# Attention over feature fields: float32r triples on whole arrays against fp32 products on 64x64 parts

## The chip, the cores and the metric

The kernel runs on all eight cores of one Trainium2 chip; each core has its own 256 rows of the batch of 2048. The metric is the device time of the slowest core, in microseconds, as the median of several runs. The profile is one execution, read on its slowest core.

## What is computed

The program takes 13 numbers and 26 categories per sample, turns each of these 39 fields into a vector of 64, runs three layers of self-attention over the fields, and ends in one logit and a sigmoid.

```python
B, NUM_NUM, NUM_CAT, VOCAB = (2048, 13, 26, 1250)
E, L, H = (64, 3, 2)
F, D = NUM_NUM + NUM_CAT, E // H
def _interact(x, wq, wk, wv, wo, wres):
    Q, K, V = [(x @ w.T).reshape(b, f, H, D) for w in (wq, wk, wv)]
    scores = jnp.einsum('bqhd,bkhd->bhqk', Q, K) / jnp.sqrt(jnp.float32(D))
    attn = jax.nn.softmax(scores, axis=-1)
    out = jnp.einsum('bhqk,bkhd->bqhd', attn, V).reshape(b, f, e)
    return out @ wo.T + x @ wres.T
num_emb = num_features[:, :, None] * W_num[None] + b_num[None]
cat_emb = cat_tables[jnp.arange(NUM_CAT), cat_features]
x = jnp.concatenate([num_emb, cat_emb], axis=1)
for l in range(L):
    x = _interact(x, W_Q[l], W_K[l], W_V[l], W_O[l], W_Res[l])
y = sigmoid(x.reshape(B, -1) @ W_final.T + b_final)
```

All of it is fp32. The query weights are multiplied into the key weights ahead of the loop, the output weights into the value weights, and the last layer's values and residual are multiplied with the final weights (`worth`, `skip`), so that layer 2 needs no mix.

## The kernel before

**Tiles.** A group is T=2 times J=3 samples: the two `t` lie on the two halves of the 128 partitions (64 features each), the three `j` side by side in the free dimension, each with F=39 fields (TOK=117 columns). A chunk is G=2 groups; a core has 22 chunks, of which the last holds one group. Every tile of a layer covers one chunk.

**One layer of one chunk.** Tokens `x` come into PSUM by TensorE's transposes of the gathered rows (`turn`, L358, layer 0) or as residual sums in `ps_y` (layers 1 and 2). ScalarE takes them three ways: a float32r copy `x_hi` (`take_high`, L610), and, after VectorE has made the rest `x_lo` (`low_part`, L779), two half copies into a tile that is zero elsewhere, `x_diag` (`take_halves`, L613); for the last layer also `x_end` for GpSimd (L646). Keys, values, worth and the residual are each three float32r products that share one result, high by high, low by high, high by low (L377, L390, L405, L411, L435). Scores are fp32 products of `x_diag` with the keys (L425): the zeros keep the two `t` apart, so one product of 128 rows gives 78 rows of queries (QROWS, both `t`). VectorE takes maxima and subtracts them, once for each group (L763, L770); ScalarE takes the exponential (L678); VectorE sums, inverts and multiplies (L745 to L761). TensorE turns the probabilities (L417), ScalarE spreads them with a mask of the three samples (`spread`, L668), and `mix_values` (L440) adds probabilities times values to the residual in `ps_y`: for each of two groups and two heads one fp32 product of 64 columns for each `t`, into that `t`'s half of the partitions.

**Order.** Each engine has its own list, written out by hand. All of them go through the same steps: step `i` does layer 0 of chunk `i`, layer 1 of chunk `i-1`, layer 2 of chunk `i-2` and the end of chunks `i-3` and `i-4`, and turns the tokens of chunk `i+1` (`chunks_at`, L204). Semaphores count chunks; every function waits for its inputs, and TensorE also for the last reader of the PSUM area that it writes. There is one area each for the scores of all layers (`ps_s`), the keys (`ps_key`), the turned probabilities (`ps_t`), the values (`ps_val`) and the worth (`ps_worth`), and one for the sums of each layer (`ps_y0`, `ps_y1`). The lists of a step stand at L500 to L586 (TensorE), L700 to L737 (ScalarE), L871 to L907 (VectorE) and L338 to L349 (GpSimd).

**GpSimd** gathers the table rows by indirect transfers, two thirds of the categories for each chunk (`gather_main`, L233) and the last third for two chunks at once (`gather_rest`, L242). A gather waits for TensorE's count of turned chunks `x_turned` (L236, L244). GpSimd also makes the number fields (L264, L273) and the two products of the end (L281, L291).

**Ahead of the loop** VectorE makes row indices out of the categories (L820 to L828); TensorE moves them to the partitions where the gathers want them, with matrices of zeros and ones (L462 to L473), and multiplies the weights (L455 to L494); ScalarE and VectorE split the weights into float32r parts (L688 to L698, L856 to L869). The first `turn` (L485) waits for the gathers and for `tok_num`. At the end two pairs of products add up the logits (L589 to L596), and VectorE, with one exponential of ScalarE, makes the sigmoid.

## Time and profile before

| | |
|---|---|
| median of 3 runs | 271.89 us (271.49 to 272.19) |
| the profiled execution's own time | 271.56 us |
| its span on the slowest core (7) | 269.7 us |
| spans of the eight cores | 268.5 to 269.7 us |
| busy: TensorE, its weight loads | 249.4 us, 233.6 us |
| busy: VectorE, ScalarE, GpSimd | 220.1 us, 225.1 us, 135.8 us |

The span goes from the first to the last instruction of the core; the device time has what lies around it as well. PE is TensorE's matmuls, PEld its weight loads, DVE VectorE, ACT ScalarE, POOL GpSimd. A matmul's record covers its way through the array, so the records of successive matmuls overlap; the work of one is read from start to start. An fp32 product stands in the trace as two MATMUL records with a weight load each, a float32r product as one. ScalarE's and VectorE's records overlap a little too where an instruction doesn't depend on the one before it.

### The profile page before, as it was taken

The numbers are of one execution on the slowest core, as the hardware profiler recorded it, in microseconds if no ns is written. First come the engines' busy times: TensorE is split into PE (matmuls) and PEld (weight loads), VectorE is DVE, ScalarE is ACT, GpSimd is POOL, SyncE is SP. The second block draws the span as 40 slices with busy tenths as digits, with TensorE's granted clock in tenths as the row PEclk, the third lists the DMA queues.
The fourth block names the chain that finished last, engine by engine and source line by source line (L and its number), as shares of the span: only waits on it lengthen the run. The fifth ranks groups of instructions, "written<-read, shape, count | busy, mean of one in ns | idle before, by whom it ended". The sixth has DMA issues, their size and how long they took to land.

```text
span 269.7 us, 7158 instructions; the slowest of 8 cores (268.5 to 269.7 us)
## 1 busy us (share of the span) xinstructions
PE 249.4 (92%) x2657; PEld 233.6 (87%) x2657; DVE 220.1 (82%) x626; ACT 225.1 (83%) x556; POOL 135.8 (50%) x172
## 2 busy tenths in 40 slices
PE   3677999999999999999999999999999999999951
PEld 3566889999999999999999999999999999998841
DVE  6634477888998898898988988998899889898772
ACT  1224589999999999999999999999999999999850
POOL 6788712084473663743835736538447364112220
PEclk9999999999999999999999999999999999999995
DMA  3000100000000000000000000000000000000000
GB/s 72 15 13 17 22 5 6 4 8 6 14 8 8 14 5 10 11 7 11 8 8 14 5 10 12 6 10 9 9 14 8 6 14 0 4 0 4 0 2 0
DMA packets 3012, 2.71 MB, mean 10 GB/s; under 512 B 1850, under 2 KB 1992, under 8 KB 2978
## 3 DMA queue, kind: packets, MB, share of 16 engines
q0 software_dynamic: 2112, 1.77, 3.4%
q8 instruction: 22, 0.36, 0.5%
q10 hardware_dynamic: 249, 0.20, 0.5%
q1 hardware_dynamic: 617, 0.28, 0.4%
q14 instruction: 12, 0.10, 0.1%
HBM read 2.24 MB, written 0.00 MB: 8 GB/s over the span
## 4 chain that ended last, share of the span: by engine, by line
PE 83%; DVE 5%; ACT 4%; POOL 3%; issue 2%; DMA 1%; POOLq 0%; DVEq 0%
PE ps_s L430 20%; PE ps_y L445 15%; PE ps_val L380 10%; PE ps_t L421 8%; PE ps_y L380 6%; PE ps_key L398 6%; PE ps_key L402 5%; PE ps_key L399 5%; PE ps_worth L380 5%; ACT mix L673 2%; DMA key_in<-in_w_key 1%; DVE den L748 1%; ACT probs L681 1%; DVE probs L759 1%; POOL tok_main L237 1%
## 5 line engine op out<-in xcount | busy, mean ns | idle before, releaser
L297 POOL TENSOR_TENSOR gain<-probs,worth 78x468 f32<-78x468 f32 (+1 forms) x22 | 30.3, 1378 | 99.7 <-ACT worth L601 99.7
L430 PE MATMUL ps_s<-keys,x_diag 128*78 128x78 f32 x774 | 66.8, 236 | 2.3 <-issue 1.7
L673 ACT ACTIVATE mix<-ps_t,same 117x312 f32<-117x312 f32 (+1 forms) x132 | 60.4, 513 | 7.4 <-PE ps_t L421 5.8
L430 PEld LDWEIGHTS ps_s<-keys,x_diag 128*78 128x78 f32 x774 | 62.4, 153 | 3.5 <-issue 2.7
L766 DVE TENSOR_REDUCE top<-ps_s 78x6 f32<-78x234 f32 x129 | 45.5, 392 | 17.5 <-PE ps_s L430 16.3
L237 POOL DMA_INDIRECT tok_main<-in_tables,row_main x44 | 45.2, 1028 | 10.3 <-issue 8.4
L748 DVE TENSOR_REDUCE den<-probs 78x12 f32<-78x468 f32 (+1 forms) x66 | 41.0, 623 | 9.6 <-ACT probs L681 7.2
L681 ACT ACTIVATE probs<-probs 78x468 f32<-78x468 f32 (+1 forms) x66 | 38.4, 584 | 12.3 <-DVE probs L773 11.8
L445 PE MATMUL ps_y<-mix,vals 117*64 117x117 f32 x688 | 45.0, 272 | 1.2 <-ACT mix L673 1.0
L773 DVE TENSOR_TENSOR probs<-ps_s,top 78x234 f32<-78x234 f32 x129 | 45.0, 388 | 0.1
L398 PE MATMUL ps_key<-x_hi,key_hi 128*128 128x234 f32 (+1 forms) x132 | 42.0, 318 | 0.5 <-ACT x_hi L601 0.5
L445 PEld LDWEIGHTS ps_y<-mix,vals 117*64 117x64 f32 x688 | 35.2, 137 | 7.1 <-issue 1.9
L601 ACT ACTIVATE keys<-ps_key 128x468 f32<-128x468 f32 (+1 forms) x66 | 36.8, 557 | 2.0 <-issue 0.5
L402 PE MATMUL ps_key<-x_lo,key_hi 128*128 128x234 f32 (+1 forms) x132 | 36.9, 280 | 0.0
L399 PE MATMUL ps_key<-x_hi,key_lo 128*128 128x234 f32 (+1 forms) x132 | 36.9, 279 | 0.0
L601 ACT ACTIVATE x_diag<-ps_y 64x234 f32<-64x234 f32 (+1 forms) x88 | 31.7, 360 | 1.0 <-DVE x_lo L787 0.5
L759 DVE TENSOR_TENSOR probs<-probs,inv 78x468 f32<-78x468 f32 (+1 forms) x44 | 27.8, 632 | 0.8
L421 PE MATMUL ps_t<-ident,probs 78*117 78x78 f32 x172 | 25.9, 273 | 2.4 <-DVE probs L759 2.4
L421 PEld LDWEIGHTS ps_t<-ident,probs 78*117 78x117 f32 x172 | 21.5, 184 | 6.2 <-issue 4.5
L398 PEld LDWEIGHTS ps_key<-x_hi,key_hi 128*128 128x128 f32 x132 | 25.9, 196 | 0.7 <-issue 0.6
L402 PEld LDWEIGHTS ps_key<-x_lo,key_hi 128*128 128x128 f32 x132 | 25.9, 196 | 0.0
L380 PE MATMUL ps_val<-val_hi,x_hi 128*117 128x256 f32 x86 | 25.9, 301 | 0.0
(119 smaller groups left out, 517.7 us busy)
## 6 DMA issues: line engine op xcount, KB each, us to landing
tok_main<-in_tables,row_main POOLq DMA_INDIRECT x44
tok_rest<-in_tables,row_rest POOLq DMA_INDIRECT x22
key_in<-in_w_key ACTq DMA_DIRECT2D x1, 144.0 KB, 3.3
val_in<-in_w_val SPq DMA_DIRECT2D x1, 144.0 KB, 3.3
res_w<-in_wres_t SPq DMA_DIRECT2D x2, 32.0 KB, 2.7
num_in<-in_num ACTq DMA_DIRECT2D x1, 52.4 KB
fin_in<-in_w_fin SPq DMA_DIRECT2D x1, 41.8 KB
cat_sb<-in_cat SPq DMA_DIRECT2D x1, 27.1 KB
```

The source lines that it names most:

```text
L237: pool.indirect_dma_start(out=tok_main[:, c, t, :], out_offset=None, in_=tab_rows, in_offset=bass.IndirectOffsetOnAxis(ap=row_main[:, c, t ...
L380: last = nc.tensor.matmul(out, w_parts[w], x_parts[x], start=(k == 0), stop=(stop and k == 2), skip_group_check=True)
L398: nc.tensor.matmul(to, w_high, high, start=True, stop=False, skip_group_check=True)
L399: nc.tensor.matmul(to, w_low, high, start=False, stop=False, skip_group_check=True)
L402: last = nc.tensor.matmul(to, w_high, low, start=False, stop=True, skip_group_check=True)
L421: last = nc.tensor.transpose(ps_t[0:TOK, k:k + QROWS], probs[n][:, g, h, :, :].rearrange("p j k -> p (j k)"), ident[0:QROWS, 0:QROWS])
L430: last = nc.tensor.matmul(ps_s[0:QROWS, k:k + H * F], x_diag[n][:, g, j, :, :].rearrange("p t q -> p (t q)"), keys[n][:, g, j, :, :].rearr ...
L445: last = nc.tensor.matmul(ps_y[n][E * t:E * (t + 1), g * TOK:(g + 1) * TOK], vals[n][:, g, t, h, :], mix[n][:, g * H + h, :, t, :], start= ...
L601: return nc.scalar.activation(to, of, ACT.Copy)
L673: last = nc.scalar.activation(mix[n][:, 0:k, j, :, :].rearrange("p n t q -> p n (t q)"), mix_t[:, 0:k, 0:QROWS], ACT.Copy, scale=same[0:TO ...
L766: nc.vector.tensor_reduce(top[n][:, g].rearrange("p j h -> p (j h)"), ps_s[0:QROWS, g * J * H * F:(g + 1) * J * H * F].rearrange("p (r k) ...
L773: last = nc.vector.tensor_tensor(probs[n][:, g].rearrange("p h j k -> p j h k"), ps_s[0:QROWS, g * J * H * F:(g + 1) * J * H * F].rearrang ...
```

## The change

It is described as: values and turns as 64x64 products, phases ordered by shape of pieces; gathers follow GpSimd's own order without waits for TensorE. The float32r parts go: keys, values, worth, residual, scores and the turning of the probabilities become plain fp32 products of at most 64 rows and 64 columns of the array, one for each `t` (rows of the array) and, where the result has more than 64 partitions or two groups, for each half of the result's partitions. Groups lie on partitions now (group 0 from partition 0, group 1 from partition 64; QROWS is 103) and the two `t` in the free dimension, for scores, probabilities, sums and worth. With that go `x_hi`, `x_lo`, `x_diag` and `x_end`: ScalarE makes one copy `x`, in two buffers. Maxima and subtractions are one instruction for a chunk. `ps_val` holds values of both layers and the worth, in two banks; `ps_y` is one bank for both layers and shares it with one group's turned probabilities. The order of each step is new on all engines. The main indices are placed before they are clamped; `place_main` and `place_rest` become windows of one tile. The output leaves in two transfers. The functions `gather_main` and `gather_rest` are not in the diff; their calls are, in GpSimd's list.

```diff
-QROWS = T * F
+HALF = P // G
+QROWS = HALF + F
...
+        x = [sb(f"x{n}", [P, 2, G, TOK]) for n in range(L)]
+        probs = [[sb(f"probs{n}", [QROWS, T, H, J, F])] for n in range(L - 1)]
+        probs.append([sb(f"probs{L - 1}_{k}", [QROWS, T, H, J, F]) for k in range(2)])
+        ps_key, ps_x = bank("ps_key"), bank("ps_x")
+        ps_ty = ctx.enter_context(nc.psum_tensor("ps_ty", [P, G, 512], F32))
+        ps_y = ps_ty[:, 1, :]
+        ps_s = ctx.enter_context(nc.psum_tensor("ps_s", [P, T, 512], F32))
+        ps_val = ctx.enter_context(nc.psum_tensor("ps_val", [P, T, 512], F32))
...
+        TILES = ((0, HALF), (HALF, TOK))
...
                     gather_next(i, 0)
                     if ahead2:
                         multiply_numbers(ahead2)
                         add_bias(ahead2)
+                    if past2 is not None:
+                        multiply_skip(past2)
                     gather_next(i, 1)
-                    if past2 is not None:
-                        multiply_skip(past2)
+                    if past3 is not None:
+                        multiply_worth(past3)
                     gather_next(i, 2)
-                    if past2 is not None:
-                        multiply_worth(past2)
...
                 def project_keys(n, c):
                     for h in range(H):
+                        for t in range(T):
+                            half = slice(E * t, E * (t + 1))
+                            last = nc.tensor.matmul(ps_key[half, h * G * TOK:h * G * TOK + groups_in(c) * TOK],
+                                                    key_w[half, n, h, :], tokens_of(n, c)[half],
...
                 def project_values(n, c):
                     for g in range(groups_in(c)):
+                        for t in range(T):
+                            for first, end in TILES:
+                                last = nc.tensor.matmul(ps_val[first:end, t, g * H * E:(g + 1) * H * E], x[n][half, c % 2, g, first:end],
+                                                        val_w[half, n, :, :].rearrange("p h e -> p (h e)"),
...
                 def project_worth(c):
                     for h in range(H):
+                        for g in range(groups_in(c)):
+                            for t in range(T):
+                                last = nc.tensor.matmul(ps_val[HALF * g:HALF * g + F, t, h * TOK:(h + 1) * TOK], out_w[half, h, :],
+                                                        x[last_l][half, c % 2, g, :], start=True, stop=True, skip_group_check=True)
...
                 def turn_probs(n, c):
+                    for t in range(T):
                         for h in range(H):
+                            for g in range(groups_in(c)):
+                                rows = slice(HALF * g, HALF * g + F)
+                                for first, end in TILES:
+                                    last = nc.tensor.matmul(ps_ty[first:end, g, k:k + F],
+                                                            probs[n][0][rows, t, h, :, :].rearrange("p j k -> p (j k)")[:, first:end],
+                                                            ident[rows, rows], start=(g == 0), stop=True, skip_group_check=True)
...
                 def score(n, c):
+                    for j in range(J):
+                        for g in range(groups_in(c)):
+                            for t in range(T):
+                                to = ps_s[HALF * g:HALF * g + F, t, 0:H * TOK].rearrange("p (h j k) -> p h j k", h=H, j=J)
+                                last = nc.tensor.matmul(to[:, :, j, :],
+                                                        x[n][half, c % 2, g, j * F:(j + 1) * F],
+                                                        keys[n][half, g, j, :, :],
...
                 def skip_into(n, c):
+                    for t in range(T):
+                        last = nc.tensor.matmul(ps_y[half, 0:groups_in(c) * TOK], res_w[half, n, :], tokens_of(n, c)[half],
+                                                start=True, stop=False, skip_group_check=True)
+                    last.then_inc(r_done[n], 1)
...
+                def take_y(n, c):
+                    act.wait_ge(y_done[n], c + 1)
+                    if n + 1 == last_l and c >= 2:
+                        act.wait_ge(skip_ready, c - 1)
+                    copy(tokens_of(n + 1, c), ps_y[:, 0:groups_in(c) * TOK]).then_inc(x_ready[n + 1], 1)
...
                 def maxima(n, c):
+                    rows = rows_in(c)
                     dve.wait_ge(s_done[n], c + 1)
+                    nc.vector.tensor_reduce(top[n][0:rows].rearrange("p t h j -> p t (h j)"),
+                                            ps_s[0:rows, :, 0:J * H * F].rearrange("p t (r k) -> p t r k", k=F),
+                                            AX, ALU.max).then_inc(top_ready[n], 1)
...
+                for a in (halves, pairs, partial, partial_skip, ps_s):
+                    last = nc.vector.memset(a[:], 0.0)
```

The new order of a step, with `this` = i, `p1` = i-1 and so on, and the wait that each TensorE function has for its PSUM area or its input where it is a new one:

```
TensorE: worth(p3)  skip_into(1,p2) [ps_y copied: x_ready of the mix before]  score(0,this) [sub_ready of score 2 before]
         turn_probs(1,p2)  values(0,this) [worth copied]  keys(1,p1)  turn(i+1)  mix(1,p2)  score(1,p1)
         skip_into(0,this) [ps_y copied]  keys(2,p2)  turn_probs(0,this)  values(1,p1)  keys(0,i+1)  score(2,p2)  mix(0,this)
ScalarE: y(0,p1)  worth(p3)  exp(2,p3)  spread(1,p2)  exp(0,this)  keys(1,p1)  y(1,p2)  values(0,this)  x(i+1)
         keys(2,p2)  spread(0,this) 1 of 3  exp(1,p1)  spread(0,this) 2 and 3  values(1,p1)  keys(0,i+1)
VectorE: max, subtract(0,this)  head logits, means, sum(p4)  sums, invert, probabilities(0,this)  max, subtract(1,p1)
         sums, invert(2,p3)  skip logits(p2)  sums, invert, probabilities(1,p1)  max, subtract(2,p2)
GpSimd:  gather  numbers(i+2)  skip(p2)  gather  worth(p3)  gather
```

## Rows read from the trace of the kernel before

**Rows 1.** Four steps: length; busy PE, PEld, DVE, ACT, POOL (instructions); clock; DMA.

```profile
121.36:164.04 42.68, 42.68 (x484) 40.39 (x483) 38.34 (x109) 40.73 (x102) 24.03 (x28) 1.00 0.05 9
```

**Rows 2.** Who waited for whom: us in total, times, longest.

```profile
POOL gain L297 <- ACT worth L601: 99.7, 22, 8.2
PE ps_key L459 <- DMA key_in<-in_w_key: 4.2, 1, 4.2
```

**Rows 3.** Timeline of TensorE: first scores of chunks 0, 1, 2, 21; first turn.

```profile
14.39 0.40 PE L369 MATMUL ps_x<-ident,tok_main 104*128 104x104 f32 x1 [2.94 <-POOL tok_num L278]
...
18.80 1.85 PE L430 MATMUL ps_s<-keys,x_diag 128*78 128x78 f32 x12 [0.70 <-issue]
...
28.65 1.88 PE L430 MATMUL ps_s<-keys,x_diag 128*78 128x78 f32 x12
...
38.61 1.00 PE L430 MATMUL ps_s<-keys,x_diag 128*78 128x78 f32 x12
...
241.57 0.58 PE L430 MATMUL ps_s<-keys,x_diag 128*78 128x78 f32 x6
```

**Rows 4.** Timeline of TensorE in one steady step: start, length, pieces.

```profile
140.17 0.54 PE L421 MATMUL ps_t<-ident,probs 78*117 78x78 f32 x4
140.51 0.35 PE L380 MATMUL ps_val<-val_hi,x_hi 128*117 128x256 f32 x1
...
141.62 1.00 PE L430 MATMUL ps_s<-keys,x_diag 128*78 128x78 f32 x12
142.42 0.35 PE L398 MATMUL ps_key<-x_hi,key_hi 128*128 128x234 f32 x1
...
142.95 0.27 PE L399 MATMUL ps_key<-x_hi,key_lo 128*128 128x234 f32 x1
143.06 0.27 PE L402 MATMUL ps_key<-x_lo,key_hi 128*128 128x234 f32 x1
143.26 1.02 PE L445 MATMUL ps_y<-mix,vals 117*64 117x117 f32 x16
```

**Rows 5.** Timeline of TensorE, cut to 143.25:143.30; then 4.1:6.3.

```profile
143.26 0.32 PE L445 MATMUL ps_y<-mix,vals 117*64 117x117 f32 x2
...
4.68 0.47 PE L459 MATMUL ps_t<-key_in 32*128 32x64 f32 x1
4.89 0.42 PE L459 MATMUL ps_key<-key_in 32*128 32x64 f32 x1
```

**Rows 6.** Groups of instructions by form: busy us, mean ns, idle before.

```profile
L766 DVE TENSOR_REDUCE top<-ps_s 78x6 f32<-78x234 f32 x129 | 45.5, 392 | 17.5 <-PE ps_s L430 16.3
L748 DVE TENSOR_REDUCE den<-probs 78x12 f32<-78x468 f32 x63 | 40.0, 634 | 9.5 <-ACT probs L681 7.2 <-issue 1.3
...
L601 ACT ACTIVATE x_diag<-ps_y 64x234 f32<-64x234 f32 x84 | 30.7, 365 | 1.0 <-DVE x_lo L787 0.5
L297 POOL TENSOR_TENSOR gain<-probs,worth 78x468 f32<-78x468 f32 x21 | 29.7, 1413 | 97.9 <-ACT worth L601 97.9
...
L787 DVE TENSOR_TENSOR x_lo<-ps_y,x_hi 128x234 fp32r<-128x234 f32 x42 | 16.9, 402 | 5.9 <-issue 4.6 <-ACT x_hi L601 1.2
...
L753 DVE RECIPROCAL inv<-den 78x12 f32<-78x12 f32 x63 | 13.9, 221 | 1.5
```

**Rows 7.** Timeline, 249.2:249.8: VectorE's end releases TensorE.

```profile
248.73 0.64 DVE L759 TENSOR_TENSOR probs<-probs,inv 78x468 f32<-78x468 f32 x1
...
249.52 0.50 PE L421 MATMUL ps_t<-ident,probs 78*117 78x78 f32 x3 [0.43 <-DVE probs L759]
```

**Rows 8.** Timeline of ScalarE in a steady step.

```profile
151.76 0.52 ACT L673 ACTIVATE mix<-ps_t,same 117x312 f32<-117x312 f32 x1
...
152.64 0.93 ACT L673 ACTIVATE mix<-ps_t,same 117x312 f32<-117x312 f32 x2
```

**Rows 9.** Timeline of the tail: one group of the last chunk on VectorE and GpSimd.

```profile
255.54 0.39 DVE L748 TENSOR_REDUCE den<-probs 78x6 f32<-78x234 f32 x1
...
263.02 0.64 POOL L297 TENSOR_TENSOR gain<-probs,worth 78x234 f32<-78x234 f32 x1 [1.81 <-ACT worth L601]
```

553 lines of the change are left out of this document (231 added, 322 removed).

## The prediction

> **What bounds the kernel now.** I read the busy times by stretch first. In four steady steps, 42.68 us, TensorE is busy for all 42.68, ScalarE for 40.73, VectorE for 38.34, GpSimd for 24.03 [rows 1]: 10.67, 10.18, 9.58 and 6.0 a step. Then the waits: the longest is GpSimd's for `worth`, 99.7 us of rest; TensorE's longest in the whole run is 4.2 us, at the start [rows 2]. So a step lasts as long as TensorE's instructions, with ScalarE half a microsecond behind it. The first scores of chunks 0, 1, 2 and 21 start at 18.80, 28.65, 38.61 and 241.57 [rows 3]. The run is thus a start of 38.61 us, 19 steps of 10.68 us (202.96), and a tail of 28.13. Span 269.70, and the profiled run's own time is 271.56, so 1.86 lies around the span. The median of the three runs, 271.89, is 0.33 above it.
>
> **TensorE, piece by piece.** I call one MATMUL a piece; an fp32 product is two pieces, a float32r product one, but the old code takes three of those for one result. Prices are from start to start. Twelve score pieces of 78 columns take 141.62 to 142.42, 0.067 each. A float32r piece of 234 columns takes 0.11 (142.95 to 143.06) [rows 4]. In `mix_values` two products write different halves of the partitions: their first pieces start together (x2 at 143.26, 0.32 long for both [rows 5]), and all eight pairs last 1.02 [rows 4]: (1.02-0.32)/7 makes a slot of 0.10 for two pieces of 117 columns. Alone, 117 columns at the score's price would be 0.10 each: the two run side by side at no loss. Products from different strips of the rows do so as well: `ps_t`, which stands behind all six pieces of `ps_key` in the program, starts at 4.68, before `ps_key`'s fourth at 4.89, and the two alternate from there [rows 5].
>
> The new code makes every product but `mix_values` and the token turns from 64x64 parts. No row shows four parts at once; I take it that they run as the pairs do, because rows show both directions of the split, and keep the other end, two at a time, for a rival. Slots of one part, after the score's price (0.86 ns a column): 0.067 for 78 columns, 0.10 for 117, 0.11 for 128, 0.20 for 234. A turned piece has 39 columns, but 64 of stationary data; four old turns with 117 of it go from 140.17 to 140.51 [rows 4], 0.085 each; 64/117 of that is 0.047, and I take 0.057. A step then is: keys 3x4 slots of 0.20, 2.40; values 2x4 of 0.11, 0.88; worth 4 of 0.10, 0.40; scores 3x6 of 0.067, 1.21; turns 2x8 of 0.057, 0.91; skips 2x2 of 0.20, 0.80; mixes 2x8 of 0.10, 1.60; tokens 0.27; sum 8.47. To this come changes of shape: into and out of the mix the first piece follows after 0.20 (143.06 to 143.26) instead of 0.11, and is itself late by 0.05; five changes a step at 0.15 make 0.75. TensorE's own work: **9.2 us instead of 10.67**.
>
> **ScalarE** loses the six half copies (0.365 each [rows 6]) and `x_end`, a copy of the same length: 2.56 less what overlaps: about 7.7 of 10.18. **VectorE** loses three `x_lo` (0.40 each, some 0.33 without overlap) and has three maxima and three subtractions of 468 elements in place of six and six of 234. A reduce of 468 costs 0.634 against two of 234 at 0.392, of which 0.31 is pitch [rows 6], so the merge itself gains next to nothing, and the subtraction now waits for the whole maximum. **GpSimd** keeps its work; its gathers keep their waits for `x_turned` in the diff, though the change is described otherwise. TensorE never waits for a gather in a step [rows 2], so I count zero either way; with that cover gone, its turn would wait.
>
> **The waits that come.** With the operand copies gone, the hand-offs decide. `ps_s`, one area for three layers' scores, stays: the last subtraction of a step ends, score 0 of the next can start 0.15 later (VectorE's end at 249.37 to TensorE's start at 249.52 [rows 7]), its six slots and the last piece's own 0.23 follow, and the maximum starts: 0.15+0.36+0.27=0.78 of rest, since nothing stands between `subtract(2)` and `maxima(0)` on VectorE. From `maxima(0)` to the end of `subtract(2)` VectorE does: maximum and subtraction, 0.64 each less 0.04 by overlap and wait, 3x1.24; head logits, means and sum, 0.63, 0.17 and 0.15, less 0.02, 0.93; sums, inverse, probabilities, 0.63, 0.22 and 0.64 [rows 6, 7] with 0.01 to the next, 2x1.50; sums and inverse 0.83 (less overlap); skip logits 0.32; end 0.07: 8.87. `sums(0)` also waits some 0.25, because `exponentials(0)` now stands behind three spreads on ScalarE. **VectorE's round: 9.9 us.**
>
> The other round goes through TensorE and ScalarE. `ps_y` is one bank now: `skip_into(1)` waits until ScalarE has copied the residual sums of the mix before it, and everything on TensorE queues behind it. From score 0: 0.41 score, 0.46 turn, 0.44 values, 0.80 keys, 0.50 tokens and change of shape (spread 1 is done in that time), 1.05 mix to its result, 0.47 copy, 0.40 skip, 0.80 keys, 0.67 turn to its result, 1.83 spread, exponential, two spreads on ScalarE (these four go from 151.76 to 153.57 [rows 8]), 0.10 hand-off, 1.05 mix, 0.47 copy, 0.40 skip: **9.85 us**. Two rounds of one length, and TensorE has 0.7 us of rest in each. I take a step of 9.95: 19x(10.68-9.95) = **13.9 us gained**; bounds 9.2 (no hand-off shows) and 10.9 (each of ten hand-offs costs 0.1 more).
>
> **Start and tail.** The main indices are clamped behind the placing product, and the float32r parts are no longer made; but four wider memsets, 1024 columns of `ps_s` among them, stand before the rest's indices on VectorE. The old first turn waits for `tok_num` until 14.39, behind the gathers that need these indices [rows 3]. I take 1.3 off for the start and 0.6 for each of two opening steps, whose chain loses `x_lo` and a half copy: **2.5 gained**; bounds 4 gained, 1 lost (twelve score pieces last 1.85 and 1.88 at 18.80 and 28.65 and 1.00 from 38.61 on, the two levels of TensorE's clock, and it could rise later where TensorE works less densely). The tail loses: groups lie on partitions now, so the last chunk with one group has as long rows as any other. Its maximum, subtraction, exponential, sums and probabilities take 0.39 each in the old form and 0.63 in the new, its `gain` 0.64 and 1.41, its head reduce 0.39 and 0.63 [rows 9, 6]: 14 instructions at 0.24, 0.78 and 0.24 make 4.4, less 0.5 for what goes; **4 lost**, bounds 2 and 6. The output in two transfers instead of one starts in parallel: 0.1.
>
> Sum, against the profiled execution: 271.56-13.9-2.5+4.0+0.1 = 259.3; with the 0.33 to the median 259.6. **Forecast 260 us**, its own range 252 to 268.
>
> **Rivals.** *Two at a time (slower).* The two pieces of an fp32 product go to the same part of the array. If the second must start before the next product's first may, only two parts run at once: per step keys 2.40 as before, values 1.76, worth 0.80, scores 2.41, turns 1.82, skips 0.80, mixes 1.60, tokens 0.27, changes 0.75: 12.6 instead of 10.68, 19x1.9=36 lost, **310 us**. It decides from the point where TensorE's step passes 10.68, at 2.8 parts at once (5.82 of the 10.68 does not share, 13.6 would). Against it: rows 5, where `ps_t` overtakes `ps_key`, and where two first pieces start together. For it: no row has four. The Trainium skill, TensorE: Matmul & The Clock Gate, Part 3, says that matmuls start and end strictly in program order, which would give just this 310; the overtaking row speaks against it, and I give it 0.13.
> *Hand-offs eat the gain (no change).* With steps of 10.4 to 10.9 from ten hand-offs of 0.05 to 0.1 more than taken, **268 to 278 us**. For it: two rounds tie at 9.9, so any slip shows. 0.20.
> *No hand-off shows (faster still).* TensorE's 9.2 sets the step: 19x1.48=28 gained, **245 us**. Against it: VectorE's order leaves nothing to do between `subtract(2)` and `maxima(0)`. 0.12.
> *Not what it says.* The gathers' waits are unchanged in the diff; as shown, that is worth zero, and has no time of its own.
>
> **How the numbers follow.** Forecast 0.55, hand-offs 0.20, two at a time 0.13, none shows 0.12. A measurement of this kernel tells about 0.3% from no change, 271.1 to 272.7. Faster: 0.55+0.12+0.05 of the hand-off case (268 to 271) = 0.72; same 0.05; slower 0.13+0.10=0.23. The range leaves out two at a time and the far half of the fastest case: 248 to 280.
>
> **What would show it.** Right: score groups of 24 pieces in some 0.4 us of starts, four pieces starting within hundredths; steady steps of 9.9 to 10; VectorE resting about 0.7 before `top` once a step, TensorE resting before `ps_y` skips and mixes; a tail from chunk 21's first score of 32 us. Wrong: score pieces 0.034 or more apart (two at a time), rest of VectorE under 0.3 a step (none shows), or a start longer than 38.6 because the clock rises late.

## The result, and the profile after

The change makes the kernel slower: **304.8 us** (304.05 to 316.05 in 4 runs) against 271.9, a ratio of 1.120 with a 95% interval of 1.1175 to 1.1227. The forecast was 260, its range 248 to 280. The run of 316.05 was a slow one, with two cores of the longer die at 309 and 314 us, and the ratio leaves it out. The page of the kernel after, read on its slowest core:

```profile
span 302.9 us, 12404 instructions; the slowest of 8 cores (262.9 to 302.9 us)
...
PE 246.1 (81%) x5457; PEld 190.6 (63%) x5457; DVE 198.2 (65%) x432; ACT 178.9 (59%) x398; POOL 137.5 (45%) x166
...
PEclk9999998999999999999999999999999999999655
...
PE 49%; DVE 24%; ACT 11%; another core or an unknown queue 7%; issue 5%; DMA 1%; POOL 0%; DVEq 0%; ACTq 0%
...
L665 ACT ACTIVATE mix<-ps_ty,same 117x312 f32<-117x312 f32 (+1 forms) x132 | 60.7, 515 | 30.5 <-PE ps_ty L420 27.0
...
L744 DVE TENSOR_REDUCE top<-ps_s 103x12 f32<-103x468 f32 (+1 forms) x66 | 42.3, 641 | 53.2 <-PE ps_s L432 30.0
...
L626 ACT ACTIVATE x<-ps_ty 128x234 f32<-128x234 f32 (+1 forms) x44 | 15.9, 362 | 29.5 <-PE ps_ty L451 29.5
```

The durations of the instructions are as forecast: a maximum of 468 elements takes 0.641. What has grown is the rest ahead of them. VectorE's maxima, ScalarE's spreads and its copies of the mix rest 53, 30 and 30 us for TensorE, and still TensorE is busy for only 81% of the span. Everybody waits for TensorE, and TensorE waits for everybody. And 7% of the chain goes to a releaser that the profile can't name.

The span line holds the lead: 262.9 to 302.9 on eight cores that do the same work. The view of the cores:

```profile
core 1: 302.9 us, clock 0.962
...
core 4: 262.9 us, clock 0.966
...
die 0 (median of its cores): 302.0 us, clock 0.965
die 1 (median of its cores): 264.0 us, clock 0.966
```

One die runs the new kernel in 264, the other in 302, at the same granted clock. The eight cores of the kernel before lie within 1.2 us of each other. So there are two results here, and the rest of this part sets core 4 against core 1. Forty microseconds of steady steps on both (busy PE, PEld, DVE, ACT, POOL with their instructions; clock; DMA share, GB/s; core 1 first):

```profile
120.00:160.00 40.00, 35.17 (x821) 27.21 (x816) 28.19 (x60) 27.24 (x61) 22.33 (x25) 1.00 0.05 10
...
120.00:160.00 40.00, 38.37 (x1002) 30.32 (x990) 34.05 (x72) 31.99 (x72) 23.99 (x28) 1.00 0.06 11
```

Core 4 gets through 1002 pieces in the time in which core 1 gets through 821, at full clock on both. From the first maximum of a chunk to that of the next is 10.02 us on cores 4 to 7 and 11.9 to 12.1 on cores 0 to 3; it was 10.68. The same place of a step, in the timeline, first on core 4:

```profile
123.24 0.57 PE L432 MATMUL ps_s<-keys,x 64*39 64x78 f32 x20
...
123.86 1.02 POOL L247 DMA_INDIRECT tok_main<-in_tables,row_main  x1 [0.18 <-issue]
...
124.21 0.65 DVE L737 TENSOR_TENSOR probs<-probs,inv 103x468 f32<-103x468 f32 x1
...
124.77 0.63 DVE L744 TENSOR_REDUCE top<-ps_s 103x12 f32<-103x468 f32 x1
...
125.16 0.61 PE L408 MATMUL ps_val<-x,out_w 64*39 64x117 f32 x16
...
126.23 0.62 PE L432 MATMUL ps_s<-keys,x 64*39 64x78 f32 x24
...
126.64 0.58 PE L420 MATMUL ps_ty<-ident,probs 39*64 39x39 f32 x28
...
126.91 0.65 DVE L744 TENSOR_REDUCE top<-ps_s 103x12 f32<-103x468 f32 x1 [0.82 <-PE ps_s L432]
```

and on core 1:

```profile
121.38 0.71 PE L432 MATMUL ps_s<-keys,x 64*39 64x78 f32 x20
...
121.53 1.02 POOL L247 DMA_INDIRECT tok_main<-in_tables,row_main  x1 [0.18 <-issue]
...
122.60 0.65 DVE L737 TENSOR_TENSOR probs<-probs,inv 103x468 f32<-103x468 f32 x1
122.60 1.02 PE L451 MATMUL ps_ty<-mix,vals 117*64 117x117 f32 x16 [0.51 <-ACT mix L665]
...
122.82 1.28 POOL L247 DMA_INDIRECT tok_main<-in_tables,row_main  x1 [0.27 <-issue]
...
123.56 0.59 PE L408 MATMUL ps_val<-x,out_w 64*39 64x117 f32 x11
...
124.40 0.43 PE L408 MATMUL ps_val<-x,out_w 64*39 64x117 f32 x5 [0.25 <-issue]
...
124.46 0.65 DVE L744 TENSOR_REDUCE top<-ps_s 103x12 f32<-103x468 f32 x1 [1.22 <-remote]
...
124.62 0.37 ACT L626 ACTIVATE x<-ps_ty 128x234 f32<-128x234 f32 x1 [1.22 <-PE ps_ty L451]
```

On core 4 the maximum follows the probabilities without rest. On core 1 the last score piece ends at 122.09 and the probabilities end at 123.25, yet the maximum starts at 124.46: 1.22 us of rest behind work that is over, and the mix's copy waits as long for a mix that ended at 123.63. TensorE then stops inside a run of 16 pieces (11 of them, then 0.25 of "issue", then 5). The trace also keeps the events of the semaphores. Set beside the ends of TensorE's pieces, these are all increments of this stretch that come over 0.1 us late on core 1, with the gathers:

```text
gather starts            121.53, 122.82                131.15
increment      last piece ends    it comes    late
scores 2            122.09         124.44     2.35
mix 0               123.63         124.60     0.97
turn 0              131.87         132.64     0.77
```

The work is done and its semaphore isn't told. Over the whole run on cores 0 to 3, of 217 increments that were due 0.4 to 1.2 us after a gather's start 212 are late. Nearly all of them belong to three groups of a step: the scores of layer 2, and the turn and the mix of layer 0. Most come 1.4 to 1.8 us after a gather's start, and one that is held into the next gather, as the scores here, waits for that too. On cores 4 to 7 none of those is late, and in the kernel before none of some 400 due in that window on its eight cores. Elsewhere nearly all increments follow the modelled ends within 0.01 to 0.07 us; an exception is the scores of layer 2 on cores 4 to 7, 0.21 late (0.06 in the run without gathers below). The Trainium skill, Perfetto Trace Analysis, Tensor Engine Instruction, says that the reported end of a matmul is an estimate, and that the semaphore update is pushed after it, when PSUM has acknowledged; this trace agrees, and shows how far the two can part: 2.25 to 2.40 us for these scores in the steady steps, and up to 3.75 us (core 3, the turn of chunk 2, over which three gathers run).

### The profile page after: what moved, and what is told of

Read it like the earlier page. It is cut to its first block, busy times and chain, and to the rows that moved or that the text cites. A ratio compares the mean times of both kernels' runs of the same rounds, so it can differ in the third digit from the quotient of the medians.

```text
span 302.9 us, 12404 instructions; the slowest of 8 cores (262.9 to 302.9 us)
## 1 busy us (share of the span) xinstructions
PE 246.1 (81%) x5457; PEld 190.6 (63%) x5457; DVE 198.2 (65%) x432; ACT 178.9 (59%) x398; POOL 137.5 (45%) x166
## 4 chain that ended last, share of the span: by engine, by line
PE 49%; DVE 24%; ACT 11%; another core or an unknown queue 7%; issue 5%; DMA 1%; POOL 0%; DVEq 0%; ACTq 0%
PE ps_key L386 10%; PE ps_ty L420 10%; PE ps_ty L451 9%; PE ps_s L432 8%; ACT mix L665 6%; DVE den L725 5%; DVE probs L751 5%; DVE top L744 5%; DVE probs L737 5%; PE ps_ty L442 4%; ACT probs L674 4%; PE ps_val L397 3%; DVE inv L731 2%; PE ps_x L373 2%
## 5 line engine op out<-in xcount | busy, mean ns | idle before, releaser
L665 ACT ACTIVATE mix<-ps_ty,same 117x312 f32<-117x312 f32 (+1 forms) x132 | 60.7, 515 | 30.5 <-PE ps_ty L420 27.0
L744 DVE TENSOR_REDUCE top<-ps_s 103x12 f32<-103x468 f32 (+1 forms) x66 | 42.3, 641 | 53.2 <-PE ps_s L432 30.0
L386 PE MATMUL ps_key<-x,key_w 64*64 64x234 f32 (+1 forms) x528 | 68.5, 364 | 1.0 <-ACT x L626 0.9
L451 PE MATMUL ps_ty<-mix,vals 117*64 117x117 f32 x688 | 45.9, 274 | 17.4 <-ACT mix L665 17.2
L725 DVE TENSOR_REDUCE den<-probs 103x12 f32<-103x468 f32 x66 | 42.0, 636 | 23.9 <-ACT probs L674 23.9
L432 PE MATMUL ps_s<-keys,x 64*39 64x78 f32 x1548 | 50.6, 238 | 8.0 <-DVE probs L751 4.4
L386 PEld LDWEIGHTS ps_key<-x,key_w 64*64 64x64 f32 x528 | 43.0, 137 | 7.0 <-issue 2.5
L674 ACT ACTIVATE probs<-probs 103x468 f32<-103x468 f32 (+1 forms) x66 | 38.9, 589 | 13.9 <-DVE probs L751 9.9
L751 DVE TENSOR_TENSOR probs<-ps_s,top 103x468 f32<-103x468 f32 (+1 forms) x66 | 42.6, 645 | 2.3
L397 PE MATMUL ps_val<-val_w,x 64*53 64x128 f32 (+1 forms) x688 | 39.8, 284 | 2.6 <-issue 0.6
```

The source lines that it names most:

```text
L386: last = nc.tensor.matmul(ps_key[half, h * G * TOK:h * G * TOK + groups_in(c) * TOK], key_w[half, n, h, :], tokens_of(n, c)[half], start=T ...
L397: last = nc.tensor.matmul(ps_val[first:end, t, g * H * E:(g + 1) * H * E], x[n][half, c % 2, g, first:end], val_w[half, n, :, :].rearrange ...
L432: last = nc.tensor.matmul(to[:, :, j, :], x[n][half, c % 2, g, j * F:(j + 1) * F], keys[n][half, g, j, :, :], start=True, stop=True, skip_ ...
L451: last = nc.tensor.matmul(ps_y[E * t:E * (t + 1), g * TOK:(g + 1) * TOK], vals[n][:, t, g, h, :], mix[n][:, t * H + h, :, g, :], start=Fal ...
L665: last = nc.scalar.activation(mix[n][:, :, j, 0:groups_in(c), :].rearrange("p n g q -> p g n q"), ps_ty[0:TOK, 0:groups_in(c), TURNED:TURN ...
L674: nc.scalar.activation(probs_of(n, c)[0:rows], probs_of(n, c)[0:rows], ACT.Exp, scale=SCALE).then_inc(exp_ready[n], 1)
```

## The experiments

**The theory**: GpSimd's gather, while it runs (1.02 us in its record) and some tenths beyond, holds TensorE's semaphore increments on one die, and 1.2 us behind the scores and the mix plus 0.77 behind the turn make the 1.9 us a step. **Rivals**: the gather's traffic does it, not GpSimd; the new stream of twice as many pieces chokes TensorE's own way of reporting; GpSimd's products slow VectorE; or the chip was a bad one.

The chips on which these ran differ in which die shows it: cores 0 to 3 on some, as above, cores 4 to 7 on others. I call it the held die.

### The same kernel again

> The changed kernel as it stands, once more. Its trace showed cores 0 to 3 at 298 to 303 us and cores 4 to 7 at 263 to 267 us with the same instructions. If this belongs to the die, the same split by die comes again. If it is chance which core falls into it, other cores are long this time.

Measured: 304.2, with 299.0 to 302.3 on cores 0 to 3 and 261.8 to 263.0 on cores 4 to 7 (the kernel before on this chip: 272.1). It repeats.

### The loop's gathers left out

```diff
-                    if 1 <= m < PAIRS:
+                    if False:
...
-                    nc.tensor.transpose(x[:, :, 0:MAIN_GROUP], tok_main[:, c].rearrange(...
+                    nc.tensor.transpose(x[:, :, 0:MAIN_GROUP], tok_main[:, c % 2].rearrange(...
```

> The changed kernel with the 60 gathers of the loop left out (every chunk takes the tokens of chunk 0 or 1, so the output is of other tokens). Theory 1, on cores 0 to 3 TensorE's semaphore increments are held back while GpSimd's gathers are under way: with no gathers in the loop no increment is late, and cores 0 to 3 take the 262 to 267 us of cores 4 to 7. Theory 2, the doubled number of TensorE instructions (5457 pieces for 2657) and their fetches delay the increments: cores 0 to 3 stay at 295 to 303 us.

Measured: **265.35**, no increment late, steps of 10.02 on all cores. The view of the cores ends in:

```profile
die 0 (median of its cores): 262.2 us, clock 0.966
die 1 (median of its cores): 262.8 us, clock 0.966
```

The dies are alike, and the 39 us between this and the kernel after go with the gathers.

### Plain transfers in their place

The rows come by SyncE's queue from the head of the table, as many rows and bytes.

```diff
+                for c in range(2, CHUNKS):
+                    if c >= 4:
+                        sp.wait_ge(x_turned, c - 3)
+                    for t in range(T):
+                        sp.dma_start(tok_main[:, c, t, :], tab_rows[0:WIDE]).then_inc(plain_main[c % 4], 16)
...
-                    gather_next(i, 0)
```

> The changed kernel with the loop's gathers replaced by plain transfers of as many rows and bytes from SyncE (the first 104 rows of the table for every chunk, so the output is of other tokens). If GpSimd's making of the gather holds the increments: none late, cores 0 to 3 at 262 to 267 us like the run without gathers. If any transfer of these bytes does: increments late after the transfers' starts, cores 0 to 3 at 275 or more.

Measured: 265.5, cores 261.7 to 263.2, none late, though on every core 74 to 97 increments fall due within 1.2 us of one of these packets. So it is GpSimd's gather, and not the bytes as such. These transfers go through another queue and in packets of 256 bytes, the bytes of a gather in packets of 2048: whether GpSimd's making of a gather or its queue's packets hold the increments isn't told apart.

### GpSimd's order of the kernel before

```diff
                     gather_next(i, 0)
+                    gather_next(i, 1)
...
-                    gather_next(i, 1)
+                    gather_next(i, 2)
...
-                    gather_next(i, 2)
```

> The changed kernel with GpSimd's order of before (second gather ahead of the skip product, third ahead of the worth product). Theory 1: the gathers move against TensorE's groups, so other increments are late, and cores 0 to 3 change by 5 us or more, either way. Theory 2: cores 0 to 3 stay within 3 us of 300; cores 4 to 7 within 3 us of 264 by both.

Measured: 288.9; 282 to 287 on the held die, 265 to 266 on the other. Only the places of GpSimd's gathers and end products are different, and 16 us come back, since each gather meets other increments: the scores 2 were 2.35 late above and are 0.88 late here. The order explains some 16 of 39 us; the gathers still fall on turns, scores and skips, and that costs the other 23.5 (288.9 less 265.35).

### More pieces, in the kernel before and in the kernel after

Is it the number of pieces? Two kernels add 64x64 pieces of one column to the kernel *before*: 32 ahead of each of the three groups of keys and the worth, and 4 ahead of each of all eleven groups of a step. Two take pieces out of the kernel *after*: `lean` turns the probabilities by four whole transposes and leaves the values untiled, and a sparse form leaves work out.

```diff
+                def pad(ps):
+                    for k in range(8):
+                        for t in range(T):
+                            half = slice(E * t, E * (t + 1))
+                            nc.tensor.matmul(ps[half, 0:1], ident[half, half], ident[half, E * t:E * t + 1],
+                                             start=True, stop=True, skip_group_check=True)
...
+                    pad(ps_key)
```

> The kernel before with 16 one-column 64x64 fp32 products (32 pieces) ahead of each of the three key groups and of the worth group, which the real products then overwrite: some 2800 more TensorE instructions of each kind, as many as the change adds. All cores get longer by the pieces, by my estimate 20 to 70 us. Theory 2: cores 0 to 3 are longer than cores 4 to 7 by 5 us or more, with increments late by 0.5 us or more. Theory 1: both dies alike within 2 us, increments on time, as in the kernel before.

> The kernel before with two one-column 64x64 products (four pieces) ahead of each of its eleven groups of keys, values, worth, turns and scores in a step, overwritten by the real ones: 44 pieces a step more. If one 64x64 piece in a group is enough to expose its increment to a gather, over half of the increments due 0.4 to 1.3 us after a gather's start are late on one die and the dies differ by 5 us or more. If it takes many pieces close together, none is late and the dies are alike within 2 us. All cores longer by 2 to 6 us a step for the changes of shape.

Measured: 383.5 (before: 272.1) and 356.0 (before: 271.6), with both dies alike (376.5 to 381.8; 348 to 354). In the first, keys due about 1.06 us after a gather are late in 24 of 33 cases, by 0.27, and a few scores by 0.2, on cores 0 to 3 alone; in the second none is in the steady steps, and one in the opening. What they cost is TensorE's own time: in the second 84 us for 11 places in 22 steps, 0.35 each, for four pieces of one column and a change of shape there and back.

```diff
-                    for h in range(H):
+                    for h in range(H if c < 2 else 1):
...
-                    for j in range(J):
+                    for j in range(J if c < 2 else 1):
```

> The changed kernel with fewer pieces in three groups of TensorE from chunk 2 on: scores for one of three positions, turned probabilities for one of two targets, worth for one of two heads (the rest of those sums is left out), 162 pieces a step for 250, the increments and the gathers as they are. If it is the density of TensorE's instructions together with a gather, under half of the increments due 0.4 to 1.2 us after a gather's start are late on cores 0 to 3, and these cores come within 8 us of the others. If it is the kind of piece, 64x64, or anything else of the program, over 80% of them stay late and the dies differ by 20 us or more.

> The changed kernel with the gathers where the change has them, but 178 pieces a step for 250: the probabilities turned by four whole transposes (4 pieces for 32), the values without the cut of the tokens (8 pieces for 16). If the pieces issued close to a gather are what waits in line for completion, the increments are late by less, above all those of the turn (0.75 us in the changed kernel) under 0.3, and the disturbed die falls from 300 to 270 to 285. If only the gather counts, the turn stays 0.7 late and the die over 290. The other die: 262 to 270.

Measured: the sparse form 276.0 with 254 to 255.5 on one die and 271.5 to 274.3 on the held one, where 255 of 270 increments in the window are over 0.1 late; `lean` 307.2, with 272 to 274 and 299 to 305. Fewer pieces in the new kernel don't end the hold, and more in the old one start it by some tenths only: as the whole cause, that rival falls.

But the pieces have a part in it. In `lean`, on the held die, the gather of a step that meets the keys of layer 2 and the turn of layer 0 holds nothing: 68 keys due 0.6 us and 68 turns due 1.17 us after its start are on time within 0.03, where the turn by 32 small pieces, due 0.71 in the kernel after, came 0.75 late. Near the other gathers of the same step the scores are 2.15 late and the mix 1.26. In the placed form of `lean` below, values by whole products due 0.57 us after a gather are on time in all of 64 steady cases on the held die; the cut values of the fourth placement, due 0.54, are 0.94 late in all of 60. So the window of 0.4 to 1.2 us is no rule for all pieces, and which of them expose an increment isn't settled here.

### Gathers placed where no increment is due

If only the meeting costs, placing must cure it. A first try moved the second gather ahead of the skip product and held the third for the keys:

> The changed kernel with GpSimd's gathers moved, nothing left out: the second gather of a step right behind the bias, the third behind the worth product and a wait for the key group of the next chunk. By the steady step of core 4 the three then start about 0.3 us ahead of a stretch in which no increment of TensorE that anyone waits for is due for 1.1 us. Theory 1, narrowed by the traces so far (on cores 0 to 3 an increment due 0.4 to 1.2 us after a gather's start comes only 1.4 to 1.6 us after it): cores 0 to 3 fall from 300 to 264 to 272 us, cores 4 to 7 stay at 262 to 266, the time is 267 to 275. If gathers hold up increments wherever they stand, cores 0 to 3 stay at 282 or more.

Measured: 296.3, 290 to 294 on the held die. A miss, and the trace says why: the first gather of the step now started 0.09 us ahead of the end of the scores 2, which were held for 2.04, the mix for 1.5. On cores 0 and 1 of the other die some scores, turns and values are late here too, by up to 0.70; they come at most 1.03 us after a gather's start. So that die isn't free of the hold: its hold is shorter. The second try waits for increments of TensorE and ScalarE, behind which nothing urgent is due:

```diff
-                    gather_next(i, 0)
                     if ahead2:
                         multiply_numbers(ahead2)
                         add_bias(ahead2)
                     if past2 is not None:
+                        pool.wait_ge(t_done[1], past2 + 1)
+                    gather_next(i, 0)
+                    if past2 is not None:
+                        pool.wait_ge(x_ready[last_l], past2 + 1)
+                    gather_next(i, 1)
+                    if past2 is not None:
                         multiply_skip(past2)
-                    gather_next(i, 1)
+                    gather_next(i, 2)
                     if past3 is not None:
                         multiply_worth(past3)
-                    gather_next(i, 2)
```

> The changed kernel with the gathers moved a second time, nothing left out: the first behind the bias and a wait for the turn of layer 1, the second ahead of the skip product and behind its wait, the third between skip and worth product. Behind the last wait there is no gather from the scores of layer 2 to the turn of layer 1, and the increments due near a gather are those of values, keys and tokens, which ScalarE takes 0.5 us or more later anyway. If a gather only holds increments near it: the disturbed die 264 to 275 us, the other 262 to 267. If the disturbed die stays at 282 or more, the place is not what counts.

Measured: **272.9** (before on this chip: 271.6); 267.7 to 268.6 and 270.4 to 271.0. Three moved gathers and two waits give back 32 of the 33 us. The late increments that are left in the steps of the held die are those that nobody waits for at once (keys, values, the token turn, the last scores; 0.2 to 0.5). But the step is 10.39 on both dies, not 10.02: VectorE's second `probabilities` takes 0.94 to 1.02 for 0.65, beside GpSimd's number and worth products. With the numbers moved behind the first gather, six runs gave 275.6 (1.010 to 1.018 of before), and the probabilities were as slow, now beside the worth.

> The second placement with one step changed: GpSimd makes the numbers' tokens behind the first gather instead of ahead of it. In the run of the second placement its product lay beside VectorE's probabilities of layer 1, which took 0.94 us for 0.65, and the step was 10.39 us on both dies for 10.02. If that overlap was the 0.37: steps of 10.0 to 10.15 on all cores, 264 to 269 us, under the kernel before. If the waits put ahead of the gathers are what costs: the step stays at 10.4 and the time at 271 to 274.

The same placing in `lean` gave 281.2, where 264 to 271 had been expected, and dies of 275 to 279, against 299 to 305 without it on the held one: the placing ends the hold there too, but the step of that kernel is 10.7 to 10.8 on all cores, for reasons that no run here separates.

### GpSimd's products out of VectorE's way

The numbers wait for `p_ready[1]` now, and the worth stands between the first two gathers:

> The second placement with GpSimd's other products moved out of VectorE's way, nothing left out: in both placed runs a GpSimd product (the worth product or the numbers) lay beside VectorE's probabilities of layer 1, which took 0.95 us for 0.65 in every step. Now the numbers wait for those probabilities, and the worth product stands between the first and the second gather. If that overlap is the 0.37 us of the step: probabilities 0.65, steps 10.0 to 10.15, the time 265 to 270, under the kernel before. If the gathers' waits cost it: steps 10.3 to 10.5, 271 to 276.

Measured: 298.1, a ratio of 1.093 to 1.101, and a miss on both dies: 294.5 to 296.1 and 279.4 to 280.0. The timeline of core 1, VectorE and then GpSimd:

```profile
121.88 0.17 DVE L778 TENSOR_TENSOR part_h<-num_h,inv 103x12 f32<-103x12 f32 x1
122.08 1.07 DVE L783 TENSOR_TENSOR partial<-part_h 103x6 f32<-103x6 f32 x1
...
124.00 1.05 DVE L743 TENSOR_TENSOR probs<-probs,inv 103x468 f32<-103x468 f32 x1
```

```profile
121.95 1.18 POOL L307 TENSOR_TENSOR gain<-probs,worth 103x468 f32<-103x468 f32 x1 [0.34 <-DVE num_h L771]
123.55 1.02 POOL L247 DMA_INDIRECT tok_main<-in_tables,row_main  x1 [0.41 <-ACT x L632]
124.60 0.95 POOL L297 TENSOR_TENSOR skip<-x,skip_w 128x234 f32<-128x234 f32 x1
```

A sum of six numbers takes 1.07 instead of 0.17, as long as the worth product beside it lasts, and `probabilities(0)` 1.05 beside the skip product. Both have two operands in SBUF; the subtraction, with one in PSUM, is never slowed. The Trainium skill, GPSIMD Engine Reference, Key points, says that GpSimd shares its SBUF interfaces with VectorE and contends with instructions with two SBUF inputs; this trace agrees, and prices it. The step is 11.0 on the other die and 11.85 to 11.9 on the held one, where the third gather now also precedes the turn 0, which comes 1.24 late.

The next version moves VectorE's means and sum behind `probabilities(0)`, where no product of GpSimd runs:

```diff
                         head_logits(past4)
-                        head_means(past4)
-                        add_heads(past4)
...
                         probabilities(0, this)
+                    if past4 is not None:
+                        head_means(past4)
+                        add_heads(past4)
```

> The fourth placement with one more move, nothing left out: VectorE's two small products of the heads go from ahead of layer 0's sums to behind its probabilities. In the fourth placement they met GpSimd's worth product (0.94 us for 0.17 on the mean), the probabilities behind them met the skip product (0.78 for 0.65), and the third gather then started ahead of the turn of layer 0. With these meetings gone: small product 0.15 to 0.2, probabilities 0.65, turn of layer 0 on time, steps of 10.0 to 10.2 on both dies, 265 to 271 us, at or under the kernel before. If the step stays at 10.4 or more, the waits themselves cost it: 272 to 280.

Measured: **272.5**, a ratio of 1.0008 (0.998 to 1.003): the same as before. Probabilities and sum have their lengths again, all groups by line on VectorE of core 1:

```profile
L743 DVE TENSOR_TENSOR probs<-probs,inv 103x468 f32<-103x468 f32 x42 | 27.1, 646 | 1.5
...
L778 DVE TENSOR_TENSOR part_h<-num_h,inv 103x12 f32<-103x12 f32 x21 | 4.8, 228 | 0.3
L783 DVE TENSOR_TENSOR partial<-part_h 103x6 f32<-103x6 f32 x21 | 4.3, 203 | 0.9 <-DVE part_h L778 0.2
```

Steps are 10.02 to 10.04 on one die and 10.08 to 10.17 on the held one, which still lost 2 to 4 us ahead of chunk 2, where the opening gathers follow each other freely.

### The opening gathers placed as well

```diff
+                    elif i == 1:
+                        pool.wait_ge(sub_ready[0], 2)
                     gather_next(i, 0)
...
+                    elif i in (0, 1):
+                        pool.wait_ge(t_done[0], i + 1)
                     gather_next(i, 1)
...
+                    elif i == -1:
+                        pool.wait_ge(sub_ready[0], 1)
                     gather_next(i, 2)
```

> The version before this one (loop gathers gated, GpSimd's products between them, VectorE's means behind the probabilities) came out at 272.5, the same as the kernel before, and its disturbed die still lost 2 to 4 us ahead of chunk 2's first maximum (38 to 40 us there, 36.5 on the other die), where the gathers of the first three steps follow each other without gates. Here only those are moved: the third gather of the first step waits for the first subtraction of chunk 0, two of the second step for chunk 0's turned probabilities, the first of the third step for the first subtraction of chunk 1 and the other two for chunk 1's turned probabilities, moments from which no increment of TensorE is due for 1.5 us. If the opening's loss is the same hold of increments: chunk 2's first maximum at 36.3 to 37.2 on both dies, spans of the disturbed die 264 to 267, about 269 us, 0.99 of before. If the opening loses something else (late data, or the clock): no change, 272 to 273, and the maximum still at 38 to 40 on one die. If gates delay the data of chunks 2 to 4: both dies later by a step's part, 274 or more.

Measured: **270.3** (269.5 to 271.4 in 6 runs) against 272.2, a ratio of 0.993 (0.991 to 0.996): it beats both kernels, by little. The chunk-2 maximum of core 7 is at 37.62 here and was at 40.17; on the other cores of its die it is 0.4 to 0.6 earlier than it was. As 36.3 to 37.2 had been expected, a part of the opening's loss is left. The timeline of core 7's VectorE:

```profile
18.55 0.65 DVE L756 TENSOR_REDUCE top<-ps_s 103x12 f32<-103x468 f32 x1 [3.68 <-PE ps_s L444]
...
28.39 0.65 DVE L756 TENSOR_REDUCE top<-ps_s 103x12 f32<-103x468 f32 x1 [6.28 <-PE ps_s L444]
...
37.62 0.65 DVE L756 TENSOR_REDUCE top<-ps_s 103x12 f32<-103x468 f32 x1 [2.19 <-PE ps_s L444]
```

and the dies:

```profile
die 0 (median of its cores): 264.5 us, clock 0.966
die 1 (median of its cores): 267.1 us, clock 0.967
```

The hold is still there, on increments that matter less: turn 0 of the opening 0.73 late, and in each step keys and values by 0.4 to 0.5 and the last scores by 0.2.

### Can the kernel before be made to show it?

In its own run the increments due under 1.2 us after a gather were never late; one due 1.27 behind a gather, a token turn in the opening, was 0.53 and 0.64 late on cores 5 and 7. Two versions hold its gathers for the spread of the probabilities, so that its mixes come due behind them, the second with a product of zeros in between for the delay:

```diff
+                    if past2 is not None:
+                        pool.wait_ge(mix_ready[1], past2 + 1)
                     gather_next(i, 1)
```

> The kernel before, with its second and third gather of a step held back by a wait each, for the spread of layer 1 and of layer 0, so that they start as the mixes do and the mixes' increments fall due 0.6 to 1.2 us after a gather's start; in the kernel before only increments of keys and values fall there, and none is late. If the kernel before was spared by where its gathers stood: over half of the mixes' increments late by 0.2 us or more on one die. If it was spared by its kind of pieces (whole rows, float32r): none late. The time 270 to 278 by either, since TensorE has work queued behind a mix.

> The kernel before with the second and third gather of a step held back by a wait for the spread of layer 1, or of the next chunk's layer 0, and then by a clearing of an unused tile, 0.5 us by my estimate: the mixes' increments fall due 0.5 to 0.9 us after a gather's start, where none of the mixes' did (1.26 and 1.4 us, and there 19 of 60 came 0.14 late in the earlier run on one die). If the place decides: over half of them late by 0.3 us or more on one die, that die longer by 3 us or more. If the kind of pieces spares the kernel before: under a tenth late, the dies alike within 2 us.

Measured: 271.8, with mixes due 1.26 us behind a gather late in 19 of 60 cases, by 0.14, on one die only; and 396.3, with 391 to 394 on all cores at a granted clock of 0.81, where those gates put the engines in a row. There 124 mixes due 0.6 behind a gather came on time, which says little, as next to nothing ran beside them. But between 38 and 52 us of this run, in its opening steps, three cores of cores 0 to 3 have scores due 0.42 to 0.46 us behind a gather and 1.07 to 1.22 late, all four have keys due 1.13 to 1.17 and 0.35 to 0.58 late, and worths due 0.60 to 0.65 come 0.83 to 1.03 late; on cores 4 to 7 none is late. So the pieces of the old kernel can be held too, on one die, and as long as those of the new one. Why its steady steps are spared stays open.

## Why the prediction was wrong

- **The step was right, where nothing is held.** Forecast 9.95, measured 10.02 on cores 4 to 7. The rests that were to show it are there: 0.82 ahead of the maximum once a step (above; 0.78 forecast), 0.40 ahead of the mix. TensorE's busy time is 38.37 in 40 us, 9.6 a step with its rests inside runs of pieces, for 9.2.
- **Four parts at once: right.** On core 4, 24 score pieces start at 126.23 and the turns behind them at 126.64: 0.41/24 is 0.017 for a piece; [rows 4] had 0.067 for one of the same columns. The two-at-a-time rival gave 310, near the result, and is wrong all the same: its mechanism would have slowed both dies, and PE's records don't show it.
- **The start: right.** Chunk 2's first score at 35.62 on core 4, for 36.1. On core 1 it is at 38.50.
- **The tail: mis-sized.** Chunk 21's first score is at 227.06 on core 4 and the span ends at 262.9: 35.8 for 28.13 before, where the step of the forecast took 4 for the loss, bounds 2 and 6; it is 7.7. Rows of PE's timeline for the last chunk's scores, and the clock by stretch of the same core:

```profile
227.06 0.50 PE L432 MATMUL ps_s<-keys,x 64*39 64x78 f32 x9
...
239.56 0.60 PE L432 MATMUL ps_s<-keys,x 64*39 64x78 f32 x12
...
249.93 1.00 PE L432 MATMUL ps_s<-keys,x 64*39 64x78 f32 x12 [0.51 <-issue]
```

```profile
237.00:242.00 5.00, 3.16 (x57) 2.35 (x57) 2.24 (x6) 2.86 (x8) 1.76 (x2) 1.00 0.01 3
242.00:247.00 5.00, 2.05 (x62) 1.62 (x61) 4.69 (x13) 2.52 (x7) 0.00 (x0) 0.83 0.00 0
247.00:252.00 5.00, 3.76 (x36) 2.69 (x36) 1.37 (x4) 0.88 (x3) 1.54 (x2) 0.50 0.01 2
```

  Besides the longer rows that the forecast counted, TensorE falls to its lower level (0.50, 1.2 GHz) within a stretch with 2.05 of 5 us busy, more than 16 us ahead of the end, and twelve score pieces take 1.00 for 0.60. The old kernel's clock is 1.00 to 261 at least, under 9 us ahead of its end. How the 7.7 splits between rows and clock was not measured. The forecast had thought of the clock for the start alone.
- **The sum without the hold.** Start 35.6, 19 steps of 10.08 (chunk 2's first score to chunk 21's), tail 35.8: the 262.9 of core 4. The kernel without gathers takes 265.35, 5.4 over the forecast and inside its own range of 252 to 268: 2.4 of it from the steps, 3.7 from the tail, less 0.5 at the start.
- **The step that failed** is "TensorE never waits for a gather in a step [rows 2], so I count zero either way". It looked at the gathers as data that may be late. In the steps their data are never late; GpSimd's running them holds what other engines wait for. The hold is worth 39 us (304.8 less 265.35); on core 1 against core 4, from maximum to maximum, 2.9 are lost ahead of chunk 2, 19 times 1.85 in the steps, and 1.9 in the tail. The steady steps of the kernel before could not show it: no increment due near one of its gathers was late there.
- **The gathers' place decides most of that term.** The change moved two of the three gathers of a step and gave every hand-off less slack. Order alone accounts for 16 us (the order of before, where the hold still costs 23.5), placing with gates for 32 and, with VectorE's sums moved and the opening placed, for 34.5. The pieces decide with it which increments are held, as `lean` shows.

**Left open**: why the steady steps of the old kernel are spared in the window in which the new one is hit (the number of pieces alone doesn't decide it, nor one 64x64 shape among them, by the runs above, but the pieces have a part); why one die is held so much longer than the other, and which one; what in GpSimd's gather holds the increments; and whether the recording of the profile takes part, since each run here was recorded.

## What to carry to other kernels

Look at the spans of all cores first: where equal work takes unequal time, compare the same step on a fast and a slow core, and set the semaphore's events beside the modelled ends, because TensorE's rows look on time when its report is late. In a kernel whose steps hang on hand-offs from TensorE, start GpSimd's gathers behind an increment after which nothing urgent is due for 1.8 us; with 32 us in three moved gathers and two waits, the place of an engine "off the critical path" can be worth more than the change. And where GpSimd computes, keep VectorE's instructions with two SBUF operands away from it.

## What the runs showed of the hardware

- A gather of GpSimd can hold TensorE's semaphore increments. On one die of a chip 212 of 217 due 0.4 to 1.2 us after its start were late and mostly came at 1.4 to 1.8, or behind the next gather if that started first; the other die showed a shorter hold, in one version up to 0.70 us. Plain transfers of the same bytes through SyncE's queue held none. Not all pieces are hit: in `lean` 136 increments due 0.6 and 1.17 us after a gather's start came on time on the held die.
- Beside held increments TensorE's own work can stop: 11 of 16 pieces, then 0.25 of rest.
- Beside a product of GpSimd, VectorE's product of 468 elements takes 0.94 to 1.05 for 0.65, and a sum of six elements 1.07 for 0.17.
- Four 64x64 parts of the array take fp32 pieces of 78 columns at 0.017 us each; going from whole products to such parts and back costs some 0.35 with four small pieces.
